# Local attention layers: the scores of unit 0 between the two halves of unit 1's values on TensorE

### Which function is being tuned?

```python
qkv = x @ Wqkv; q, k, v = split(qkv)             # 16 heads of 64
q = l2norm(q) * qs; k = l2norm(k) * ksc          # then rotary tables on q and k
sim = einsum('bhwie,bhwje->bhwij', bq, bk2) * 8  # windows of 64, look at this one and the one before
sim = where(mask, -max, sim)
attn = softmax(sim, -1)
out = einsum('bhwij,bhwje->bhwie', attn, bv2)
return merge(out) @ Wo                           # then x += ..., layer norm, W1, a * gelu(gate), W2, x += ...
```

### What does the change do?

In the list of TensorE, the piece `("scores", 0, 0)` (scores of unit 0 of the current step) changes places with `("values_b", 1, -1)` (second phase of unit 1's values of the step before). No piece, wait, buffer or other engine's list is changed.

```diff
     ORDER["tensor"] = [
...
         ("w1", 1, -3), ("w1", 2, -3), ("project", 11, 0), ("project", 10, 0), ("w1", 3, -3), ("w1", 4, -3), ("w1", 5, -3), ("values_a", 1, -1),
-        ("values_b", 1, -1), ("scores", 0, 0), ("project", 0, 1), ("project", 1, 1), ("xn", 0, -2), ("project", 2, 1), ("values_a", 2, -1),
+        ("scores", 0, 0), ("values_b", 1, -1), ("project", 0, 1), ("project", 1, 1), ("xn", 0, -2), ("project", 2, 1), ("values_a", 2, -1),
         ("scores", 1, 0), ("values_b", 2, -1), ("project", 3, 1), ("w2", 0, -3), ("w2", 1, -3), ("w1", 0, -2), ("project", 4, 1), ("xs", 0, 2),
```

### Where does the old version spend its time?

The page is one execution under the profiler, slowest core; times in us unless marked ns, Lnnn a source line. Parts: engine busy times, 40 slices in busy tenths (PEclk is TensorE's granted clock), DMA queues, the critical chain, the costliest instruction groups (busy, mean ns, idle before and its releaser), DMA issues.

```text
span 3481.7 us, 102040 instructions
## 1 busy us (share of the span) xinstructions
PE 3287.7 (94%) x38106; PEld 2270.1 (65%) x38106; DVE 2690.0 (77%) x8770; ACT 2114.0 (61%) x6700; POOL 2249.9 (65%) x2083
## 2 busy tenths in 40 slices
PE   8899999886789999999999999999999999999998
PEld 6566766563446666666666666666666666666667
DVE  3688878774498888888887878888888788888873
ACT  4455555453266666666666766666766666666663
POOL 1677777676387667667666667667667667667650
PEclk9799999897899999999999999999999999999999
DMA  4677777778165565665665556565565555665552
GB/s 139 163 189 189 186 179 181 179 186 223 59 188 157 141 180 162 169 162 156 174 163 159 153 157 183 153 183 138 148 195 162 162 157 153 171 182 163 142 151 67
DMA packets 460045, 565.96 MB, mean 163 GB/s; under 512 B 51456, under 2 KB 396320, under 8 KB 458016
## 3 DMA queue, kind: packets, MB, share of 16 engines
q1 hardware_dynamic: 418448, 425.06, 44.2%
q0 software_dynamic: 40960, 134.25, 15.9%
q10 hardware_dynamic: 144, 0.13, 0.0%
HBM read 368.26 MB, written 178.45 MB: 157 GB/s over the span
## 4 chain that ended last, share of the span: by engine, by line
PE 69%; issue 2%; DVE 2%; POOL 0%; DMA 0%; ACT 0%; SPq 0%; DVEq 0%; POOLq 0%; ACTq 0%
PE pj L1875 28%; PE pj L1948 13%; PE y_ps L1931 9%; PE y_ps L1957 7%; PE o_ps L1906 6%; PE sc L1891 4%; PE tp L1853 1%; DVE l_probs L2159 0%; DVE l_qk_sin L2119 0%; DVE l_qk_cos L2117 0%; DMA l_qkT<-parked_qk 0%; DVE l_ss L2110 0%; DMA l_qk_gain<-in_gains 0%; DVE l_qk_turned L2143 0%; DVE l_p_turned L2176 0%
## 5 line engine op out<-in xcount | busy, mean ns | idle before, releaser
L1875 PE MATMUL pj<-w_qkv,l_xT 128*128 128x512 f32 x2304 | 1084.9, 608 | 13.5 <-ACT l_qk_sq L1997 10.7
L1816 POOL TENSOR_TENSOR l_qk_rot<-l_qk_cos,l_qk_sin 128x512 f32<-128x512 f32 x376 | 547.4, 1456 | 626.6 <-DVE l_qk_sin L2119 626.1
L1875 PEld LDWEIGHTS pj<-w_qkv,l_xT 128*128 128x128 f32 x2304 | 419.7, 192 | 431.7 <-issue 396.7
L511 POOL DMA_INDIRECT f_rows<-in_emb,f_expert x512 | 505.6, 987 | 225.6 <-issue 142.4
L2006 ACT ACTIVATE l_probs<-l_probs,l_low 128x96 f32<-128x96 f32 x1536 | 553.2, 367 | 5.0 <-DVE l_low L2159 4.4
L2159 DVE CUSTOM_DVE_ANT_0 l_probs<-sc,l_shut,l_r_q 128x96 f32<-128x96 f32 x1536 | 385.0, 308 | 208.6 <-PE sc L1891 208.3
L1948 PE MATMUL pj<-l_xnT,l_w 128*128 128x256 f32 x2112 | 481.1, 380 | 2.8 <-issue 2.8
L1948 PEld LDWEIGHTS pj<-l_xnT,l_w 128*128 128x128 f32 x2112 | 402.9, 191 | 96.4 <-issue 23.2
L1821 POOL TENSOR_TENSOR l_r_q<-l_ssm,l_minus_half 128x8 f32<-128x8 f32 x188 | 337.9, 1797 | 15.7
L1931 PE MATMUL y_ps<-w_o,l_oT 128*128 128x256 f32 x1536 | 339.6, 379 | 1.8 <-ACT l_oT L1978 1.8
L2119 DVE TENSOR_TENSOR l_qk_sin<-l_qk_raw,l_rope 128x512 f32<-128x512 f32 x384 | 337.5, 879 | 0.0
(11 more groups left out here) (328 smaller groups left out, 5750.4 us busy)
## 6 DMA issues: line engine op xcount, KB each, us to landing
parked_qk<-l_qk_turned SPq DMA_DIRECT2D x192, 512.0 KB, 3.0
l_qkT<-parked_qk SPq DMA_DIRECT2D x384, 256.0 KB, 5.4
parked_p<-l_p_turned SPq DMA_DIRECT2D x384, 192.0 KB, 2.4
l_pT<-parked_p SPq DMA_DIRECT2D x768, 96.0 KB, 2.7
w_qkv<-in_L_ffn_Wqkv SPq DMA_DIRECT2D x12, 1024.0 KB, 7.8
l_w<-in_ff_w SPq DMA_DIRECT2D x6, 1408.0 KB, 7.5
f_rows<-in_emb,f_expert POOLq DMA_INDIRECT x512
w_o<-in_L_ffn_Wo SPq DMA_DIRECT2D x6, 1024.0 KB
```

What stands on the lines that cost most here:

```text
L511: pool.indirect_dma_start(rows[:, j % RH, k, :], None, dram["emb"], bass.IndirectOffsetOnAxis(ap=expert[:, n % 2, at:at + 1], axis=0)).the ...
L1816: pool.tensor_tensor(qk_rot[:, i % ROTS, :], qk_cos[:, b, :], qk_sin[:, b, :], ALU.add).then_inc(rotated if s == 0 else pool_front, 1)
L1875: last = pe.matmul(pj[b][:, :], xT[:, k, t * P:(t + 1) * P], w_qkv[:, k, s * INNER + c * 512:s * INNER + (c + 1) * 512], start=(k == 0), s ...
```

### How long did it take before?

| | before |
|---|---|
| time, median of 3 runs | 3476.87 us (3475.12 to 3482.71) |
| profiled execution, its own time | 3483.59 us |
| its span | 3481.7 us |
| PE busy in the span | 3287.7 us (94%) |
| DVE busy | 2690.0 us (77%) |
| POOL busy | 2249.9 us (65%) |
| ACT busy | 2114.0 us (61%) |
| mean granted TensorE clock | 0.968 |

### What happened to the run time?

Change in run time: -0.3%.

Over 11 runs each, the kernel after takes 3472.31 us median (3465.11 to 3478.23) and the kernel before 3482.52 us (3475.12 to 3488.72). The medians differ by 10.2 us. The ratio is 0.997, with a 95% interval of 0.9958 to 0.9982: 10.4 us faster (3482.52 x 0.003), between 6.3 and 14.6 us. The three runs known ahead of the prediction had a median of 3476.87 us, 5.65 us under that of the eleven.

A forecast was written before the change was run, and what follows sets the result against it. TensorE was taken as the bound: 47 steps x 0.37 = 17.4 us, less about 2 us for other waits, gives 15.4 us off 3476.87 us. Predicted 3461.5 us, from 3456 to 3469, with chance 0.87 of faster by over 0.2%.

The forecast's parts named there:

- TensorE is the bound, the other engines have room: Local stage: TensorE busy 51.37 of a 51.5 us step, VectorE 42.54, ScalarE 34.72, GpSimd 34.69; TensorE must stay last.
- The wait between the halves is worth 0.37 us a step: Unit 1's group on TensorE: 2.19 us, against 1.82 us for the same work with scores between the value halves.
- 128 value matmuls: TensorE's reordered pieces: the same 128 value and 64 score matmuls issued in another order, nothing removed.
- I take off about 2 us for steps in which TensorE waits for something else.: Over the 47 steps where the pair meets: deduction from 17.4 us, leaving a gain of 15.4 us, 0.44%.
- The base: Time of the kernel before, 3476.87 us, from which the forecast gain was subtracted.
- ScalarE's read of the first projection keeps its slack: Read ends at 2500.18 us, freeing the bank the third projection writes from 2501.05; slack shrinks from 0.87 to 0.50 us.
- The strongest way to the other side: ScalarE or the probabilities' memory round trip is later in many steps; TensorE waits, 47 x 0.2 = 9 us lost: 3486 us.

### Why was the prediction half right?

Forecast was 3461.5 us, 15.4 us faster, with a range of 3456 to 3469 us. Measured was 3472.31 us against 3482.52 us, 10.4 us faster by the ratio (0.997, interval 0.9958 to 0.9982). Direction and mechanism were right, the size was 1.5 times the measured one, and the time lies 3 us above the range.

**The main cause of the outcome.** The exchange takes 0.38 us out of a step, and about one step in four does not keep it, because TensorE stops there for its next block of instructions. TensorE's instructions are brought to it by DMA in blocks of 256, 16 KB each. The gain is made in dense small matmuls, which use up 256 instructions in 1.8 us. When the DMA engines are full of data at that time, the next block arrives late and sets when TensorE goes on, whatever order it worked in: each stop of over 0.6 us ended 1.2 to 1.8 us after the end of such a transfer. Of 41 steps in the middle of the layers, 31 became shorter; the ten with such stops came out 2.7 us longer in sum (545.0 against 542.3 us, means of three profiles of either order), where 3.8 us less had been due. The 41 steps together gave 8.7 us of 15.6, so about 7 us were lost: 3.5 us in longer stops, and an estimated 3 us because the granted clock fell to its lower level (0.50, 1.2 GHz) behind more of them. Taken from 17.9 us for all steps that leaves 11 us, beside 10.4 us measured (6.3 to 14.6). What proves it is the kernel in which one 1 MB load was moved 10 us away from these groups: the time that the 41 steps took beyond 41 times the shortest shrank from 34.8 to 10.3 us, the kernel took 3438.97 us, and the same exchange was then worth 17.2 us (3456.2 against 3438.97 us).

**TensorE is the bound, the other engines have room.** Right: a clean step shortened by exactly what TensorE saved, 51.50 to 51.12 us, and no other engine became the last. VectorE's wait for scores fell from 208.6 to 169.5 us.

**The wait between the halves is worth 0.37 us a step.** Right: the group of unit 1's values with the scores in it went from 2.19 to 1.81 us. With the other three groups of the step pulled apart as well, the clean step grew from 51.50 to 52.62 us, three times 0.37. The forecast spoke of 128 value matmuls in the group; the trace has 64, and 64 of the scores. The sum did not use the count.

**"I take off about 2 us for steps in which TensorE waits for something else."** This term was mis-sized, and is the step that failed. It should have been about 7 us, and no row stood behind the 2. The table of waits named the cause only as "issue", and one clean step was taken for all 47. Listing the lengths of all steps would have shown ten of 41 steps longer than 51.50 us by 1.3 to 7.3 us, 28.0 us together. A saving in a step whose end is set by a transfer is not kept there.

**The base.** The forecast subtracted from 3476.87 us, a median of three. The median of eleven runs is 3482.52 us. Of the 10.8 us by which the forecast of 3461.5 us missed, 5.65 us is this and 5.2 us the mis-sized gain (15.4 against 10.2 between the medians); with the later base alone the same gain would have given 3467.1 us. So the scatter of a median of three did as much to the miss as the mechanism did.

**ScalarE's read of the first projection keeps its slack.** Right: after the change it ends at 2500.00 + 0.58 = 2500.58 us in the step read, and the third projection begins at 2501.33 us. The slack went from 0.87 to 0.75 us, less than the forecast's 0.50 had it.

**The strongest way to the other side, a later end of unit 1's values costing 0.2 us a step.** It did not occur: no clean step grew. Part of the later half was hidden in the same group, as the whole group ends 0.38 us earlier.

**What stays open.** With 56 semaphore increments added a step, blocks came late at places of the step where they had been on time, though the DMA engines were nearly idle when the transfer would usually have begun; why is not known. So full DMA engines are one cause of a late block, and not the only one. Why the clock fell behind more of the stops in the new order is open too: behind a stop of 2.55 us it stayed at full speed before and went to the lower level after.

### What carries over to other kernels?

Read the length of every step, not of one: multiply a local saving by the steps that keep it, and look in the others for stops with no wait in the program. Where an engine issues hundreds of tiny instructions in a few us, keep bulk transfers out of those microseconds; one load of 1 MB moved 10 us later was worth 33 us here (3472.31 to 3438.97), three times the change under study. And take the base from as many runs as the effect needs: a median of three lay 5.65 us off.

### What did the runs show of the hardware?

- TensorE's instructions arrive in blocks of 256 (211 transfers of 16 KB for some 54,090 instructions). Stops at block ends lasted up to 4.7 us in dense groups, and each lay behind the same number modulo 256, also when 56 instructions a step were added. TensorE went on 1.2 to 1.8 us after the end of a block's transfer, at all 165 stops of over 0.6 us.
- The block's transfer comes later beside data traffic: with the DMA engines full it began 5.05 us behind the start of the block before, 1.8 us after TensorE had run dry; at half that traffic it began after 1.0 us, and the stop was 0.30 us.
- Stops can cost more than their length: behind a stop of 2.55 us the granted clock was 0.60 on average over 3.4 us and the step took 56.24 us; behind a stop of the same length in the old order it stayed at 1.00 and the step took 54.37 us.
- A stop takes back a saving entirely: with stops in every second step, the steps that had one were 54.13 us in either order, the others 51.92 and 51.52 us.
- Added semaphore increments are not free on TensorE even beside long matmuls: 56 of them cost 0.4 us a step.
